# Relative-position attention: q and k parts staged by 24-row transfers of two heads in place of a repeated source

## The chip, the cores and the metric

One core of a Trainium2 chip. The metric is the time of one execution on the device in microseconds (us). Engines: PE (matmuls; PEld is its weight load), DVE, ACT, POOL, and SP, which here only issues DMAs and waits. 16 DMA engines move data between DRAM and the on-chip memory (128 partitions).

## The reference

Two layers, each `x + s * g` with `s` an attention and `g` a gate from a feed-forward net. The part that matters is the attention of the first layer, over 4 batches of 512 tokens, 16 heads of 8 elements:

```
q, k, v = heads(xn @ Wq.T), heads(xn @ Wk.T), heads(xn @ Wv.T)      # (4, 16, 512, 8)
rp = heads(sinusoids @ Wr.T)                                        # (16, 1023, 8)
AC = einsum('bhid,bhjd->bhij', q + u_bias, k)
BD = rel_shift(einsum('bhid,hjd->bhij', q + v_bias, rp))
out = softmax((AC + BD) / sqrt(8)) @ v
```

## The kernel before

A pair is one batch and one head; there are 64. The products of q with k and with rp are taken in bf16 at nearly fp32 precision: each operand is split into three bf16 parts, and one matmul contracts over 72 rows (8 elements x 3 parts of q x 3 parts of k), so that q's rows have to stand three times in the 72 partitions and k's rows shifted by one part each time.

Start: q + v_bias (`qv`), q + u_bias (`qu`) and k are projected for all batches, split into parts by ACT, DVE and POOL (`part1`, `rest`, `part2`, `part3`) in the tile `parts` (which lies in `arena`), and SP stores them to DRAM as `qv_parts`, `qu_parts` and `k_parts` (L334 to L340), one transfer for a batch and operand, with k's first two parts once more. `rp` goes the same way into `rp_st` (L326, L331). Then come the feed-forward net of the first layer on PE and ACT and, between its matmuls, the raw position scores of the first AHEAD = 4 pairs (the lead stage). ACT's first gate waits for all part stores (L641), because `raw_sb` reuses their room.

Attention stage, one turn a pair n. PE makes the raw position scores of pair n + 4 (`raw`, L1156: 5 chunks of 512 columns from `qv_st` and `rp_st`), ACT and DVE copy them to `raw_sb` (L638, L869; two buffers, one for even and one for odd pairs), SP stores them as a window of 1280 KB to DRAM (`store_window`, L374) and loads an earlier one back skewed by one column a row (`load_window`, L384, 1024 KB in rows of 2 KB, into `bd`), which does the relative shift. For pair n itself PE makes the scores (L1202) from `qu_st` and `k_st`, DVE adds the window (L879), POOL shifts (L495), PE transposes (L1211), ACT takes exponentials (L657), PE multiplies by v (L1225) and collects two heads at a time (L1235).

All transfers of this stage are issued by SP in one written order; an issue that has to wait holds all behind it. For pair n: `load_quk(n+2)`, `load_window(n+2)` (after the store of that pair has landed), `load_qv(n+6)` (after PE's raw matmuls of pair n+4), `store_window(n+4)` (after the copies of its last two chunks). `qv_st` has two slots of a pair, `qu_st` and `k_st` three. The source of a q load is built by hand:

```
return bass.AP(at.tensor, at.offset, [[0, SPLITS], [L, SPLITS * DH], [1, L]])
```

that is 3 repeats (step 0) x 24 rows of 512 elements, read from DRAM `(batch, head, d, part, n)`.

Of the kernel before, what the change touches and what calls it, by code (L numbers as in the profile page):

```python
# [11 lines left out]
BF16 = mybir.dt.bfloat16  # L12
# [15 lines left out]
SLOTS = 2 * SPLITS - 1  # L28
ROWS = SPLITS * SPLITS * DH

PAIRS = NB * H
# [4 lines left out]
BD_RING = 3  # L36
ST_RING = 3
T_LAG = 2
# [50 lines left out]
def build(nc, w, Wq, Wk, Wv, Wr, u_bias, v_bias, w_gate, w_up, w_down,  # L89
          Wqkv, bqkv, Wproj, bproj, Wr1, Wi, Wo, c_small, c_place, out):  # L90
    ctx = ExitStack()
    with ctx:
        def sb(name, shape, dt=F32):
            return ctx.enter_context(nc.sbuf_tensor(name, shape, dt))

        def sem(name):
            return ctx.enter_context(nc.semaphore(name))


        qv_parts = nc.dram_tensor("qv_parts", (NB, H, DH, SPLITS, L), BF16, kind="Internal").ap()  # L100
        qu_parts = nc.dram_tensor("qu_parts", (NB, H, DH, SPLITS, L), BF16, kind="Internal").ap()
        k_parts = nc.dram_tensor("k_parts", (NB, H, DH, SLOTS, L), BF16, kind="Internal").ap()
        rp_parts = nc.dram_tensor("rp_parts", (DH, SLOTS, H, 2 * L), BF16, kind="Internal").ap()
# [26 lines left out]
        rp_st = sb("rp_st", [P, H, 2 * L], BF16)  # L130
        qu_st = sb("qu_st", [P, ST_RING, L], BF16)
        qv_st = sb("qv_st", [P, 2, L + 2], BF16)
        k_st = sb("k_st", [P, ST_RING, L], BF16)
        v_ext = sb("v_ext", [P, 2, TPB, H, VS])
# [5 lines left out]
        qkv = arena[:, 0:T * QKVR].rearrange("p (t c) -> p t c", t=T)  # L140
        rest = sb("rest", [P, 2, L])
        work = sb("work", [P, 7680])

        def area(at, *shape):
            n = int(np.prod(shape))
            names = "abcd"[:len(shape)]
            return work[:, at:at + n].rearrange(f"p ({' '.join(names)}) -> p {' '.join(names)}",
                                                **dict(zip(names, shape)))
# [44 lines left out]
        ld_qv = [sem(f"ld_qv{i}") for i in range(2)]  # L193
        ld_quk = [sem(f"ld_quk{i}") for i in range(ST_RING)]
        window_out = [sem(f"window_out{i}") for i in range(2)]
# [27 lines left out]
        def raw_bank(g):  # L223
            return B(6) if g < AHEAD * CHUNKS else B(4 + g % 2)
# [21 lines left out]

        rests = [rest[:, 0, :], rest[:, 1, :], area(4096, L), area(4096 + L, L), area(3584, L)]
        th = area(2560, 3, L)
# [60 lines left out]
        def _(sp):  # L309
# [24 lines left out]
            for b in range(NB):  # L334
                for kind, scr in enumerate((qv_parts, qu_parts, k_parts)):
                    after_part3(sp, 3 * b + kind)
                    sp.dma_start(scr[b].rearrange("h d s n -> (h d) s n")[:, 0:SPLITS],  # L337
                                 parts[:, kind, b]).then_inc(parts_out[b], 16)
                sp.dma_start(k_parts[b].rearrange("h d s n -> (h d) s n")[:, SPLITS:],
                             parts[:, 2, b, 0:SPLITS - 1]).then_inc(parts_out[b], 16)  # L340

            def q_rows(scr, n):

                at = scr[n // H, n % H]
                return bass.AP(at.tensor, at.offset, [[0, SPLITS], [L, SPLITS * DH], [1, L]])

            def load_qv(n):

                if n % H == 0:
                    sp.wait_ge(parts_out[n // H], 64)  # L350
                if n >= 2:
                    sp.wait_ge(S["raw_done"], CHUNKS * (n - 1))
                sp.dma_start(qv_st[0:ROWS, n % 2, 0:L],  # L353
                             q_rows(qv_parts, n)).then_inc(ld_qv[n % 2], 16)

            def load_quk(n):

                slot = n % ST_RING
                if n % H == 0:
                    sp.wait_ge(parts_out[n // H], 64)  # L360
                if n >= ST_RING:
                    sp.wait_ge(S["scored"], TPB * (n - ST_RING + 1))
                sp.dma_start(qu_st[0:ROWS, slot, :], q_rows(qu_parts, n)).then_inc(ld_quk[slot], 16)
                for r in range(SPLITS):
                    rows = slice(r * SPLITS * DH, (r + 1) * SPLITS * DH)
                    sp.dma_start(k_st[rows, slot, :], k_parts[n // H, n % H, :, r:r + SPLITS]).then_inc(ld_quk[slot], 16)

# [21 lines left out]
            load_quk(0)  # L389
            load_quk(1)  # L390
            for n in range(AHEAD):
                load_qv(n + 2)
                store_window(n)
                if n >= 2:
                    load_window(n - 2)
            for n in range(PAIRS):
                if n + 2 < PAIRS:
                    load_quk(n + 2)
                if n + 2 < PAIRS:
                    load_window(n + 2)  # L400
                if n + AHEAD + 2 < PAIRS:
                    load_qv(n + AHEAD + 2)
                if n + AHEAD < PAIRS:
                    store_window(n + AHEAD)

            for i in range(TPB):
# [6 lines left out]
        def _(pool):  # L413
            pool.memset(eps_col[:, :], EPS).then_inc(S["init"], 1)
            pool.memset(b_row[:, 3 * D:QKVR], 0.0).then_inc(S["init"], 1)
            pool.memset(qv_st[:, :, L:], 0.0).then_inc(S["init"], 1)
            pool.dma_start(b_row[:, 0:3 * D], bqkv.partition_broadcast(P)).then_inc(in_b1, 16)
# [140 lines left out]
        def _(act):  # L558
# [81 lines left out]
            for b in range(NB):  # L640
                act.wait_ge(parts_out[b], 64)  # L641
            for j in range(3 * NB):
# [446 lines left out]
        def _(pe):  # L1089
# [52 lines left out]
            def raw(g):  # L1142

                n, c = divmod(g, CHUNKS)
                h = n % H
                if c == 0:
                    pe.wait_ge(ld_qv[n % 2], 16 * (n // 2 + 1))
                    if n in (0, 3):
                        pe.wait_ge(ld_rp[n // 3], 48)
                if g < AHEAD * CHUNKS:  # L1150
                    if g:
                        after_raw_out(pe, g - 1)
                elif g >= AHEAD * CHUNKS + 2:
                    after_raw_out(pe, g - 2)
                for at, width, q, e in PIECES[c]:
                    ins = pe.matmul(raw_bank(g)[:, at:at + width], qv_st[0:ROWS, n % 2, q:q + P], rp_st[0:ROWS, h, e:e + width],  # L1156
                                    start=True, stop=True)
                ins.then_inc(S["raw_done"], 1)
# [36 lines left out]
            def scores(U):  # L1195

                n, i = divmod(U, TPB)
                if i == 0:
                    pe.wait_ge(ld_quk[n % ST_RING], 64 * (n // ST_RING + 1))
                if U >= 2:  # L1200
                    pe.wait_ge(S["summed"], U - 1)
                pe.matmul(B(U % 2), qu_st[0:ROWS, n % ST_RING, i * P:(i + 1) * P], k_st[0:ROWS, n % ST_RING, :],  # L1202
                          start=True, stop=True).then_inc(S["scored"], 1)
# [170 lines left out]
```

## Time and profile before

| | |
|---|---|
| median of 3 runs | 768.78 us (768.7 to 772.02) |
| the profiled execution | 769.82 us, span 768.0 us from the first to the last instruction |
| mean granted PE clock | 0.827 of full speed |
| busy share of the span | PE 73%, DVE 52%, ACT 45%, POOL 35% |
| DMA | 71174 packets, 180.43 MB, mean 235 GB/s |

A busy share is a mean over stages with different limits. The chain that ended last is followed back from the last instruction to whatever released each step; a wait is put down to what came last. A DMA share is the mean busy share of the 16 DMA engines: 0.50 can be eight engines all the time, or all of them half of it. Only issues of a DMA stand under SP; its transfer runs on after that.

### The profile page before, as it was taken

What the parts mean: (1) busy time and instruction counts of PE and PEld (TensorE: products, weight loads), DVE (VectorE), ACT (ScalarE), POOL (GpSimd) and SP (SyncE); (2) the same over time, 40 slices, a digit from 0 to 9 for tenths busy, and PEclk for the clock granted to TensorE, in tenths of its full rate; (3) what the DMA queues carried; (4) which work ended last, traced back from release to release, by engine and by line L of the source; (5) the groups of instructions that cost most, each with busy time, mean ns of one, the idle gap of its engine ahead of it and who ended that gap; (6) DMA issues with size and microseconds to landing.
All of it is one profiled execution on the core that took longest, in us unless ns stands there. A gap on an engine that the chain in (4) does not pass through costs nothing.

```text
span 768.0 us, 10412 instructions
## 1 busy us (share of the span) xinstructions
PE 557.9 (73%) x3261; PEld 340.4 (44%) x3261; DVE 401.3 (52%) x970; ACT 343.0 (45%) x671; POOL 270.6 (35%) x365
## 2 busy tenths in 40 slices
PE   2753867777778887777777878888887797484564
PEld 0431644444445454544454545555555454242332
DVE  2653345444445444444444444444554444889976
ACT  1563345544445445444544445444554454561232
POOL 2464004333333332333333232323333334157442
PEclk9775799988988888889988887777888889798577
DMA  8382379888888888888888888888888880000000
GB/s 214 129 307 82 144 261 352 301 305 296 313 300 294 305 313 302 297 309 308 301 287 304 291 304 288 297 312 312 301 296 310 320 274 9 1 0 0 15 14 27
DMA packets 71174, 180.43 MB, mean 235 GB/s; under 512 B 5120, under 2 KB 27136, under 8 KB 62856
## 3 DMA queue, kind: packets, MB, share of 16 engines
q1 hardware_dynamic: 69648, 178.80, 65.3%
q10 hardware_dynamic: 1376, 0.70, 0.3%
q0 software_dynamic: 96, 0.26, 0.3%
q8 instruction: 27, 0.44, 0.3%
q14 instruction: 27, 0.22, 0.1%
HBM read 87.73 MB, written 92.01 MB: 234 GB/s over the span
## 4 chain that ended last, share of the span: by engine, by line
DMA 46%; PE 21%; DVE 12%; ACT 9%; SPq 6%; issue 5%; POOL 1%; ACTq 0%; POOLq 0%; DVEq 0%
DMA windows<-arena 43%; PE bank L1235 5%; SPq L353 4%; PE bank L1211 4%; PE bank L1156 4%; ACT work L665 2%; ACT work L657 2%; DVE v_ext L1019 2%; PE bank L1177 2%; DVE xn L1035 2%; DMA k_parts<-arena 2%; DMA work<-in_c_place 1%; PE bank L1167 1%; SPq L337 1%; ACT arena L638 1%
## 5 line engine op out<-in xcount | busy, mean ns | idle before, releaser
L495 POOL TENSOR_SCALAR work<-work,s_max 128x512 f32<-128x512 f32 x256 | 178.0, 696 | 396.0 <-DVE s_max L879 395.8
L638 ACT ACTIVATE arena<-bank 128x512 f32<-128x512 f32 x200 | 120.3, 602 | 240.9 <-DMA windows<-arena 189.8
L1156 PE MATMUL bank<-rp_st,qv_st 72*128 72x128 bf16 (+2 forms) x768 | 130.4, 283 | 110.8 <-ACT arena L638 65.5
L1211 PE MATMUL bank<-small,work 128*128 128x128 f32 x1024 | 178.4, 303 | 13.6 <-ACT work L657 11.9
L657 ACT ACTIVATE work<-bank 128x512 f32<-128x512 f32 x256 | 151.1, 607 | 55.1 <-PE bank L1211 52.6
L879 DVE CUSTOM_DVE_ANT_0 work<-bank,arena 128x512 f32<-128x512 f32 x172 | 117.7, 686 | 102.6 <-PE bank L1202 102.4
L1211 PEld LDWEIGHTS bank<-small,work 128*128 128x128 f32 x1024 | 141.4, 158 | 58.3 <-issue 36.2
L1156 PEld LDWEIGHTS bank<-rp_st,qv_st 72*128 72x128 bf16 x768 | 65.1, 111 | 203.9 <-ACT arena L638 76.6
L869 DVE COPY arena<-bank 128x512 f32<-128x512 f32 x120 | 82.9, 691 | 124.5 <-PE bank L1156 124.4
L1202 PE MATMUL bank<-k_st,qu_st 72*128 72x512 bf16 x256 | 108.3, 423 | 1.2 <-DVE s_max L879 1.2
L1225 PE MATMUL bank<-work,v_ext 128*32 128x512 f32 x512 | 91.8, 800 | 0.7 <-ACT work L657 0.7
L879 DVE CUSTOM_DVE_ANT_0 work<-bank,w_nat 128x512 f32<-128x512 f32 x84 | 57.5, 686 | 51.9 <-PE bank L1202 51.9
L1235 PEld LDWEIGHTS bank<-small,work 128*128 128x128 f32 x256 | 44.0, 258 | 1.6 <-ACT work L665 1.6
L1235 PE MATMUL bank<-small,work 128*128 128x18 f32 x256 | 42.9, 306 | 0.7 <-ACT work L665 0.7
L1295 PE MATMUL bank<-w_nat,xnT 128*128 128x512 f32 x64 | 34.7, 692 | 7.1 <-DVE xn L1035 6.4
L1202 PEld LDWEIGHTS bank<-k_st,qu_st 72*128 72x128 bf16 x256 | 27.3, 107 | 14.8 <-issue 9.3
L728 ACT ACTIVATE work<-bank,work 128x128 f32<-128x128 f32 x64 | 18.3, 370 | 26.9 <-PE bank L1295 26.5
L838 DVE SCALAR_TENSOR_TENSOR work<-work,bank 128x512 f32<-128x512 f32 x12 | 8.2, 683 | 36.8 <-ACT work L624 36.8
L1295 PEld LDWEIGHTS bank<-w_nat,xnT 128*128 128x128 f32 x64 | 13.9, 229 | 25.9 <-issue 16.2
L1167 PE MATMUL bank<-xn,w_nat 128*128 128x512 f16 x48 | 18.1, 526 | 6.3 <-POOL xn L453 6.3
L879 DVE DVE_READ_ACCUMULATOR2_ANT s_max<- 128x1 f32 x256 | 21.2, 83 | 0.0
L665 ACT ACTIVATE work<-bank 128x512 f32<-128x512 f32 x32 | 18.9, 592 | 2.9 <-PE bank L1225 2.9
(149 smaller groups left out, 470.4 us busy)
## 6 DMA issues: line engine op xcount, KB each, us to landing
windows<-arena SPq DMA_DIRECT2D x64, 1280.0 KB, 11.5
arena<-windows SPq DMA_DIRECT2D x43, 1024.0 KB, 11.2
w_nat<-windows SPq DMA_DIRECT2D x21, 1024.0 KB, 11.2
qv_st<-qv_parts SPq DMA_DIRECT2D x64, 72.0 KB
qu_st<-qu_parts SPq DMA_DIRECT2D x64, 72.0 KB
k_st<-k_parts SPq DMA_DIRECT2D x192, 24.0 KB
rp_st<-rp_parts SPq DMA_DIRECT2D x3, 624.0 KB
qv_parts<-arena SPq DMA_DIRECT2D x4, 384.0 KB, 4.2
```

The costliest lines, as they stand in the source:

```text
L495: pool.tensor_scalar(s_sb[:, U % 4, :], s_sb[:, U % 4, :], -1.0, s_max[:, U % 8:U % 8 + 1], ALU.mult, ALU.add).then_inc(S["shifted"], 1)
L638: act.activation(raw_spot(g), raw_bank(g), ACT.Copy).then_inc(S["raw_act"], 1)
L657: act.activation(probT[:, n % 2, :, i * P:(i + 1) * P], B(2 + U % 2).rearrange("p (c q) -> p c q", c=TPB), ACT.Exp, scale=SCALE).then_inc( ...
L665: act.activation(o_sb[:, n // 2 % 2, :], B(6), ACT.Copy).then_inc(S["o_out"], 1)
L869: dve.tensor_copy(raw_spot(g), raw_bank(g)).then_inc(S["raw_dve"], 1)
L879: dve.tensor_tensor_reduce(s_sb[:, U % 4, :], B(U % 2), bd[n % BD_RING][:, i, :], -1.0, BIG, ALU.add, ALU.min, s_max[:, U % 8:U % 8 + 1]). ...
L1156: ins = pe.matmul(raw_bank(g)[:, at:at + width], qv_st[0:ROWS, n % 2, q:q + P], rp_st[0:ROWS, h, e:e + width], start=True, stop=True)
L1202: pe.matmul(B(U % 2), qu_st[0:ROWS, n % ST_RING, i * P:(i + 1) * P], k_st[0:ROWS, n % ST_RING, :], start=True, stop=True).then_inc(S["scor ...
L1211: ins = pe.transpose(B(2 + U % 2)[:, c * P:(c + 1) * P], s_sb[:, U % 4, c * P:(c + 1) * P], ident)
L1225: ins = pe.matmul(B(6)[c * VS:(c + 1) * VS, :], v_ext[:, b % 2, c, h, :], probT[:, n % 2, c, :], start=(n % 2 == 0), stop=(n % 2 == 1))
L1235: ins = pe.matmul(B(7)[:, i * OW:(i + 1) * OW], o_sb[:, g % 2, i * P:(i + 1) * P], pick, start=True, stop=True)
L1295: ins = pe.matmul(moe_bank(k)[:, a, :], xnT[:, t * P:(t + 1) * P], wc[:, 4 * a:4 * a + 4, :].rearrange("p e c -> p (e c)"), start=True, st ...
```

## The change

The parts in DRAM get the order (batch, d, part, head, n), so that for one d and part the rows of neighbouring heads follow each other. Part stores go out one part at a time: 3 for qv, 3 for qu, 5 for k in each batch. Loads are made for two heads (GROUP) at a time: for each of the three blocks of 24 partitions one transfer for qv, one for qu and one for k. `qv_st`, `qu_st` and `k_st` have two slots of two pairs. `load_qv` moves behind `store_window`, in odd turns; `load_quk` is issued in even turns. The tile `rest` goes; its two rows use the second half of `v_ext`, which is filled later. PE waits for loads at even pairs alone.

```diff
-        qv_parts = nc.dram_tensor("qv_parts", (NB, H, DH, SPLITS, L), BF16, kind="Internal").ap()
+        qv_parts = nc.dram_tensor("qv_parts", (NB, DH, SPLITS, H, L), BF16, kind="Internal").ap()
...
-        qu_st = sb("qu_st", [P, ST_RING, L], BF16)
-        qv_st = sb("qv_st", [P, 2, L + 2], BF16)
-        k_st = sb("k_st", [P, ST_RING, L], BF16)
+        qu_st = sb("qu_st", [P, 2, GROUP, L], BF16)
+        qv_st = sb("qv_st", [P, 2, GROUP, L + 2], BF16)
+        k_st = sb("k_st", [P, 2, GROUP, L], BF16)
...
-        rests = [rest[:, 0, :], rest[:, 1, :], area(4096, L), area(4096 + L, L), area(3584, L)]
+        v_room = v_ext[:, 1].rearrange("p c h d -> p (c h d)")
+        rests = [v_room[:, 0:L], v_room[:, L:2 * L], area(4096, L), area(4096 + L, L), area(3584, L)]
...
-                    sp.dma_start(scr[b].rearrange("h d s n -> (h d) s n")[:, 0:SPLITS],
-                                 parts[:, kind, b]).then_inc(parts_out[b], 16)
-                sp.dma_start(k_parts[b].rearrange("h d s n -> (h d) s n")[:, SPLITS:],
-                             parts[:, 2, b, 0:SPLITS - 1]).then_inc(parts_out[b], 16)
+                    for s in range(SLOTS if kind == 2 else SPLITS):
+                        sp.dma_start(scr[b, :, s].rearrange("d h n -> h d n"),
+                                     parts[:, kind, b, s % SPLITS]).then_inc(parts_out[b], 16)
...
+            def load_qv(g):
+
+                b, h = divmod(GROUP * g, H)
+                if h == 0:
+                    sp.wait_ge(parts_out[b], 16 * PARTS_OUT)
+                if g >= 2:
+                    sp.wait_ge(S["raw_done"], CHUNKS * GROUP * (g - 1))
                 for r in range(SPLITS):
                     rows = slice(r * SPLITS * DH, (r + 1) * SPLITS * DH)
-                    sp.dma_start(k_st[rows, slot, :], k_parts[n // H, n % H, :, r:r + SPLITS]).then_inc(ld_quk[slot], 16)
+                    sp.dma_start(qv_st[rows, g % 2, :, 0:L],
+                                 qv_parts[b, :, :, h:h + GROUP].rearrange("d s h n -> (d s) h n")).then_inc(ld_qv[g % 2], 16)
+
+            def load_quk(g):
+
+                b, h = divmod(GROUP * g, H)
+                if h == 0:
+                    sp.wait_ge(parts_out[b], 16 * PARTS_OUT)
+                if g >= 2:
+                    sp.wait_ge(S["scored"], TPB * GROUP * (g - 1))
+                for r in range(SPLITS):
+                    rows = slice(r * SPLITS * DH, (r + 1) * SPLITS * DH)
+                    sp.dma_start(qu_st[rows, g % 2].rearrange("a h n -> a (h n)"),
+                                 qu_parts[b, :, :, h:h + GROUP].rearrange("d s h n -> (d s) (h n)")).then_inc(ld_quk[g % 2], 16)
+                    sp.dma_start(k_st[rows, g % 2].rearrange("a h n -> a (h n)"),
+                                 k_parts[b, :, r:r + SPLITS, h:h + GROUP].rearrange("d s h n -> d s (h n)"))\
+                        .then_inc(ld_quk[g % 2], 16)
...
             load_quk(0)
-            load_quk(1)
             for n in range(AHEAD):
-                load_qv(n + 2)
                 store_window(n)
+                if n % GROUP == 1:
+                    load_qv((n + 3) // GROUP)
                 if n >= 2:
                     load_window(n - 2)
+            load_quk(1)
             for n in range(PAIRS):
-                if n + 2 < PAIRS:
-                    load_quk(n + 2)
+                if n % GROUP == 0 and n + 2 * GROUP <= PAIRS and n >= GROUP:
+                    load_quk(n // GROUP + 1)
                 if n + 2 < PAIRS:
                     load_window(n + 2)
-                if n + AHEAD + 2 < PAIRS:
-                    load_qv(n + AHEAD + 2)
                 if n + AHEAD < PAIRS:
                     store_window(n + AHEAD)
+                if n % GROUP == 1 and n + AHEAD + 3 < PAIRS:
+                    load_qv((n + AHEAD + 3) // GROUP)
```

## Rows read from the trace of the kernel before

**Rows 1.** The page: busy tenths of the DMA engines in 40 slices of the span.
```profile
DMA  8382379888888888888888888888888880000000
```
**Rows 2.** The page: the chain that ended last, shares by line.
```profile
DMA windows<-arena 43%; PE bank L1235 5%; SPq L353 4%; PE bank L1211 4%; PE bank L1156 4%; ACT work L665 2%; ACT work L657 2%; DVE v_ext L1019 2%; PE bank L1177 2%; DVE xn L1035 2%; DMA k_parts<-arena 2%; DMA work<-in_c_place 1%; PE bank L1167 1%; SPq L337 1%; ACT arena L638 1%
```
**Rows 3.** The chain in order of time: start us, us, what.
```profile
122.38 11.47 DMA windows<-arena
...
310.50 11.37 DMA windows<-arena
...
325.89 1.47 SPq L353
...
585.83 10.99 DMA windows<-arena
...
602.12 0.75 SPq L353
```
**Rows 4.** Timeline of SP's issues: start us, us of the issue, line, what.
```profile
315.86 2.94 SPq L353 DMA_DIRECT2D qv_st<-qv_parts  x1
318.91 0.76 SPq L374 DMA_DIRECT2D windows<-arena  x1
...
619.88 0.34 SPq L374 DMA_DIRECT2D windows<-arena  x1
```
**Rows 5.** Waits from 130 to 620 us: us in total, times, longest us.
```profile
ACT arena L638 <- DMA windows<-arena: 185.7, 52, 5.1
...
PEld bank L1156 <- DMA qv_st<-qv_parts: 64.3, 31, 2.7
```
**Rows 6.** Windows from:to: us, busy of five engines, PE clock, DMA share, GB/s.
```profile
32.80:34.80 2.00, 2.00 (x7) 0.81 (x5) 1.27 (x3) 1.95 (x4) 1.16 (x1) 1.00 0.51 163
...
52.00:53.00 1.00, 0.18 (x1) 0.14 (x2) 0.00 (x0) 0.00 (x0) 1.00 (x2) 0.50 1.04 419
...
68.60:69.60 1.00, 0.15 (x2) 0.15 (x3) 0.96 (x3) 0.80 (x2) 0.00 (x0) 0.50 0.07 23
...
81.20:82.40 1.20, 1.20 (x7) 1.20 (x7) 0.00 (x0) 0.00 (x0) 0.00 (x0) 0.50 0.18 77
...
104.00:105.50 1.50, 1.05 (x11) 0.81 (x9) 0.37 (x1) 0.42 (x1) 0.00 (x0) 1.00 1.04 403
...
116.62:619.88 503.26, 400.54 (x2583) 251.50 (x2584) 236.64 (x619) 236.51 (x442) 166.38 (x242) 0.84 0.85 304
...
299.50:302.00 2.50, 2.00 (x16) 0.79 (x15) 1.72 (x5) 1.55 (x3) 1.43 (x3) 1.00 0.96 339
...
303.50:306.00 2.50, 0.84 (x8) 0.56 (x6) 0.71 (x3) 0.90 (x2) 1.39 (x2) 1.00 0.95 393
```
**Rows 7.** DMA issues, KB, us to landing: stores issued at 76.57, 116.62; result stores.
```profile
windows<-arena SPq DMA_DIRECT2D x1, 1280.0 KB, 6.4
...
windows<-arena SPq DMA_DIRECT2D x1, 1280.0 KB, 8.6
...
out<-x SPq DMA_DIRECT2D x4, 256.0 KB, 2.3
```
**Rows 8.** Issues by tile: ns min/median/max of one issue.
```profile
L353 SPq DMA_DIRECT2D qv_st<-qv_parts x64: 700/1545/3233, 55.5 to 602.1; - x64
...
L363 SPq DMA_DIRECT2D qu_st<-qu_parts x64: 717/732/2255, 59.0 to 625.0; - x64
...
L366 SPq DMA_DIRECT2D k_st<-k_parts x192: 651/969/1764, 61.3 to 628.1; - x192
```
**Rows 9.** Part stores: SP's timeline, durations (ns), the chain, ACT's wait.
```profile
42.57 7.09 SPq L337 DMA_DIRECT2D qv_parts<-arena  x1
...
L337 SPq DMA_DIRECT2D k_parts<-arena x4: 320/599/794, 37.9 to 53.5; - x4
...
54.31 11.56 DMA k_parts<-arena
...
ACT L624 <- DMA k_parts<-arena: 15.0, 1, 15.0
```

More of the change, by code:

```diff
@@ L29 @@
 ROWS = SPLITS * SPLITS * DH
+PARTS_OUT = 2 * SPLITS + SLOTS
 PAIRS = NB * H
@@ L36 @@
 BD_RING = 3
-ST_RING = 3
+GROUP = 2
 T_LAG = 2
@@ L97, in sem @@
             return ctx.enter_context(nc.semaphore(name))
-        qv_parts = nc.dram_tensor("qv_parts", (NB, H, DH, SPLITS, L), BF16, kind="Internal").ap()
-        qu_parts = nc.dram_tensor("qu_parts", (NB, H, DH, SPLITS, L), BF16, kind="Internal").ap()
-        k_parts = nc.dram_tensor("k_parts", (NB, H, DH, SLOTS, L), BF16, kind="Internal").ap()
+        qv_parts = nc.dram_tensor("qv_parts", (NB, DH, SPLITS, H, L), BF16, kind="Internal").ap()
+        qu_parts = nc.dram_tensor("qu_parts", (NB, DH, SPLITS, H, L), BF16, kind="Internal").ap()
+        k_parts = nc.dram_tensor("k_parts", (NB, DH, SLOTS, H, L), BF16, kind="Internal").ap()
         rp_parts = nc.dram_tensor("rp_parts", (DH, SLOTS, H, 2 * L), BF16, kind="Internal").ap()
@@ L140, in build @@
         qkv = arena[:, 0:T * QKVR].rearrange("p (t c) -> p t c", t=T)
-        rest = sb("rest", [P, 2, L])
         work = sb("work", [P, 7680])
@@ L193, in build @@
         ld_qv = [sem(f"ld_qv{i}") for i in range(2)]
-        ld_quk = [sem(f"ld_quk{i}") for i in range(ST_RING)]
+        ld_quk = [sem(f"ld_quk{i}") for i in range(2)]
         window_out = [sem(f"window_out{i}") for i in range(2)]
@@ L336, in _ @@
                     after_part3(sp, 3 * b + kind)
-                    sp.dma_start(scr[b].rearrange("h d s n -> (h d) s n")[:, 0:SPLITS],
-                                 parts[:, kind, b]).then_inc(parts_out[b], 16)
-                sp.dma_start(k_parts[b].rearrange("h d s n -> (h d) s n")[:, SPLITS:],
-                             parts[:, 2, b, 0:SPLITS - 1]).then_inc(parts_out[b], 16)
-            def q_rows(scr, n):
-                at = scr[n // H, n % H]
-                return bass.AP(at.tensor, at.offset, [[0, SPLITS], [L, SPLITS * DH], [1, L]])
@@ L347, in load_qv @@
[L347 to L363, printed above, removed]
+                    for s in range(SLOTS if kind == 2 else SPLITS):
+                        sp.dma_start(scr[b, :, s].rearrange("d h n -> h d n"),
+                                     parts[:, kind, b, s % SPLITS]).then_inc(parts_out[b], 16)
@@ L415, in _ @@
             pool.memset(b_row[:, 3 * D:QKVR], 0.0).then_inc(S["init"], 1)
-            pool.memset(qv_st[:, :, L:], 0.0).then_inc(S["init"], 1)
+            pool.memset(qv_st[:, :, :, L:], 0.0).then_inc(S["init"], 1)
             pool.dma_start(b_row[:, 0:3 * D], bqkv.partition_broadcast(P)).then_inc(in_b1, 16)
@@ L640, in _ @@
             for b in range(NB):
-                act.wait_ge(parts_out[b], 64)
+                act.wait_ge(parts_out[b], 16 * PARTS_OUT)
             for j in range(3 * NB):
@@ L1145, in raw @@
                 h = n % H
+                slot = n // GROUP % 2
+                if c == 0 and n % GROUP == 0:
+                    pe.wait_ge(ld_qv[slot], 16 * SPLITS * (n // (2 * GROUP) + 1))
                 if c == 0:
-                    pe.wait_ge(ld_qv[n % 2], 16 * (n // 2 + 1))
                     if n in (0, 3):
@@ L1155, in raw @@
                 for at, width, q, e in PIECES[c]:
-                    ins = pe.matmul(raw_bank(g)[:, at:at + width], qv_st[0:ROWS, n % 2, q:q + P], rp_st[0:ROWS, h, e:e + width],
+                    ins = pe.matmul(raw_bank(g)[:, at:at + width], qv_st[0:ROWS, slot, n % GROUP, q:q + P], rp_st[0:ROWS, h, e:e + width],
                                     start=True, stop=True)
@@ L1197, in scores @@
                 n, i = divmod(U, TPB)
-                if i == 0:
-                    pe.wait_ge(ld_quk[n % ST_RING], 64 * (n // ST_RING + 1))
+                slot = n // GROUP % 2
+                if i == 0 and n % GROUP == 0:
+                    pe.wait_ge(ld_quk[slot], 32 * SPLITS * (n // (2 * GROUP) + 1))
                 if U >= 2:
                     pe.wait_ge(S["summed"], U - 1)
-                pe.matmul(B(U % 2), qu_st[0:ROWS, n % ST_RING, i * P:(i + 1) * P], k_st[0:ROWS, n % ST_RING, :],
+                pe.matmul(B(U % 2), qu_st[0:ROWS, slot, n % GROUP, i * P:(i + 1) * P],
+                          k_st[0:ROWS, slot, n % GROUP, :],
                           start=True, stop=True).then_inc(S["scored"], 1)
```

## The prediction

> **What bounds the kernel now.** I read the strip of busy tenths first: from the seventh of 40 slices to the 33rd the 16 DMA engines are busy eight or nine tenths of the time [rows 1]. That is the attention stage, the part that the change works on. Then the chain that ended last: the store of a window (`windows<-arena`) alone is 43% of the span [rows 2]. In order of time the chain goes from one such store to the next but one, because `raw_sb` has two buffers: a store lands after some 11.4 us, then ACT may evacuate the raw scores of the pair after next, PE runs the rest of that pair, SP spends an issue on `qv_st`, and the next store follows [rows 3]. The return path from landing to the issue at L353 is 4.0 us at 310.50 (lands 321.87, issue 325.89) and 5.3 us at 585.83 (lands 596.82, issue 602.12). From the store at 122.38 (pair 5) to the last at 619.88 (pair 63) [rows 3, 4] there are 58 pairs in 497.5 us: 8.58 us a pair.
>
> The waits say the same from the engines' side: ACT waits 185.7 us for window stores, and PE's weight loads 64.3 us for `qv_st` [rows 5], a transfer of 72 KB. SP once sits 2.94 us in that one issue, and the store behind it goes out 3 us later than it might [rows 4].
>
> Why are the engines not at ten tenths, then, if transfers are what everyone waits for? Because they are loaded unevenly. In the lead stage a window store with only one `qv_st` load ahead of it leaves, at its end, a DMA share of 0.18 (the stretch from 81.20) [rows 6]: 2.9 of 16 engines still at work while the others have finished. The store itself is split evenly over 128 rows, so those three had something else to do: the one q load. Its source begins with a dimension of 3. A load of 24 rows alone (`rp_st`) gives 0.51 (from 32.80) [rows 6], 8.2 engines.
>
> So I add up one pair on an engine of the three. Rates per busy engine are GB/s over 16 times the share [rows 6]: stores 393/(16 x 0.95) = 25.9 (303.50), window loads 403/(16 x 1.04) = 24.2 (104.00) or, with others in the way, 339/(16 x 0.96) = 22.1 (299.50), rows of 1 KB 23/(16 x 0.07) = 20.5 (68.60). Store 80 KB: 3.17 us. Load 64 KB: 2.71 to 2.97. qv and qu, 144 KB over 3 engines, 48 KB: 2.40. k, 72 KB over 8 engines like the other 24-row load, 9 KB: 0.45. Sum 8.73 to 8.99 us, against 8.58 measured: within 5%, as near as a share of 0.07 lets one read. Three engines are busy all the time and set the pace. The same sum is 6.6 us where only k is added and 6.1 on the remaining eight. The mean of these would be a share of 0.78, where 0.85 is seen (from 116.62) [rows 6]; so packets take longer in the crowd than the sum has it, which I keep for the range.
>
> The Trainium skill ("DMA: Bandwidth & Descriptors", section "Why a DMA increments its semaphore by 16 and not by 1") says that a transfer runs on the largest number of engines up to 16 that divides the sizes of the slowest dimension of both its sides. This gives 3 for the repeated source and 8 for 24 rows from a source whose slowest dimension is the 8 of `d`, as `rp_st` and `k_st` have it; the shares of 0.18 and 0.51 agree.
>
> **The change, part by part.** *q loads.* The repeated source becomes three transfers of 24 merged rows for each of qv and qu, two heads at a time. Bytes are the same (72 KB a pair each); only the spread changes. How many engines 24 merged rows take is not in the trace of before; the nearest row is the other 24-row load, 8 engines, and the far bound is 16. With 8: qv in 1 KB rows 9 KB, 0.45 us; qu, now in 2 KB rows like the window loads, 9 KB at 24.2, 0.38; k, 2 KB rows too, 0.38. With store 3.17 and load 2.97: 7.35 us on the busiest engine. With 16: 6.94. Below that, with loads at 24.2, 6.68. I take 8 engines, as the nearest row, and 7.4 us a pair, a little over the sum because now eight engines have to line up and not three.
>
> By the same section 24 merged rows would run on 12 engines, and the sum would be 7.07 us a pair, 19 us less over the stage than the 7.4 that I take; no run here shows it yet.
>
> Does anything else stop at more than 7.4? The return loop: a store lands in 6.4 us with a q load ahead of it and 8.6 with a window load ahead [rows 7]; plus 4.0 to 5.3 of return path, without L353's issue, which now stands behind the store: 12.6 to 13.9 us for two pairs, 6.3 to 7.0 a pair. Under 7.4. PE is busy 400.54 of 503.26 us (from 116.62) [rows 6], 6.83 us a pair at a granted clock of 0.84: under 7.4 too, but near. Both say that little is won below 7.
>
> *SP's issues.* Per two pairs SP now issues 2 qv, 2 qu, 6 k; after, 3 + 3 + 3. At the shortest durations of now, 0.65 to 0.72 us [rows 8], nine take 6.2 us, plus two stores and two window loads at most 0.8 each, 3.2: 9.4 of 14.8 us, so it is hidden under the transfers. But they come in a lump: at even pairs three qv, three qu and three k stand between one store and the next window load. That load is wanted two pairs after its issue, and that covers 6.2 us; without the cover DVE's `add_scores` would be late next. PE's wait for `qv_st` goes: the load for a pair is issued at least three pairs ahead, where it was two. I count no separate gain for it, since it is a symptom of the three engines.
>
> *Part stores at the start.* 16 stores become 44, each 128 rows of 1 KB in place of 3 and 2 KB. Bytes stay 4 x 1408 KB, 352 KB an engine: at 419/(16 x 1.04) = 25.2 GB/s (from 52.00) [rows 6] 14.3 us, at 20.5 for 1 KB rows 17.6. These stores are on the path: the last one lands 11.56 us after its issue at 54.31, and ACT waits 15.0 us for it [rows 9]. So +3.3 us; not below 0, since no byte is saved. From above: 28 more issues at a median of 0.60 us are 16.8, of which the 7.09 us that SP already loses in one blocked issue [rows 9] cover a part: +9.7.
>
> *Nothing:* `rests` in half of `v_ext` in place of a tile of its own (same operations, and POOL clears `v_ext` only behind all parts); fewer semaphore waits on PE; the memset of `qv_st`'s pad, eight columns a row and not four, at the very start.
>
> **Sum.** The profiled execution took 769.8 us, 1.8 more than its span and 1.0 more than the median; I forecast for it. 58 pairs x (8.58 - 7.40) = 68.4 us off, 3.3 on: 769.8 - 68.4 + 3.3 = 704.7, as a forecast of the median 704. A change of under 0.5% (3.8 us) can't be told from none here.
>
> **Rivals.**
> *The mixed rate is the limit.* A pair moves 2520 KB. When loads and stores overlap, 339 GB/s were seen (from 299.50) [rows 6]; at that rate 7.6 us a pair is the floor, and with PE or the return loop adding a few tenths 8.0: 769.8 - 58 x 0.58 + 3.3 = 739. For it: the missing 0.07 of the share. Against: 393 and 403 GB/s in other stretches.
> *Deeper.* Spread over 12 or more engines, queues run empty and the return loop sets the pace at 6.7 us: 769.8 - 58 x 1.88 + 3.3 = 664. For it: landings of 6.4 us in the lead stage. Against: PE's 6.83 us.
> *Slower: SP's lump.* An issue of `qv_st` takes 1.55 us at the median and up to 3.2 [rows 8]. If that is the price of such a transfer, and not of a full queue on three engines, nine issues plus 3.2 us set the pair. The point from which it decides is (17.16 - 3.2)/9 = 1.55 us each; at 1.9 the pair takes 10.15 us: 769.8 + 58 x 1.57 + 3.3 = 864. Against: the same issue at its shortest is 0.70.
> *Start-up pays per transfer.* If each of 28 more part stores costs what a store of 256 KB takes to land at the end, 2.3 us [rows 7], that is 64 us: 766, no change. Against: between 52 and 53 us all engines were busy at 419 GB/s, so stores overlap. Beside it, the same page of the Trainium skill ("Rules for kernel authors") says that many small transfers should be merged and that under 64 KB one mostly pays overhead, which speaks against 24 to 48 KB loads too; the row at 52 us disagrees for stores, and no row shows the loads.
> *The spread is not what it seems*, and the pair stays at 8.5 us or so: 769.8 - 5 + 3.3 = 768.
>
> **Chances.** Forecast (7.1 to 7.7 a pair, 687 to 722) 0.58; mixed rate 0.16; deeper 0.12; slower by SP 0.08; start-up per transfer 0.02; no change in the spread 0.04. Faster is the first three, 0.86; same the last two but a little, 0.05; slower 0.09. The range leaves out the slow and unchanged cases (0.14) and the ends of two others: low 668 (6.8 a pair), high 748 (8.15 a pair).
>
> **What would show it.** Stores in the middle landing in 8 to 10 us, not 11.5; stores of the same buffer some 14.8 us apart, not 17.2; a DMA share of 0.93 or more in the attention stage, without dips to 0.2 to 0.4 once a pair; no PE wait for `qv_st`; SP's issues at L353 near 0.7 us. The last part store landing near 69 us. Wrong if the store still lands after 11 us with all engines evenly busy (mixed rate), if SP never rests (lump), or if PE waits for nothing and its clock sets the pair.

## The result and the profile after

| | before | after |
|---|---|---|
| median | 769.1 us (768.7 to 772.02, 4 runs) | 695.32 us (692.03 to 698.89, 4 runs) |
| ratio | | 0.9059 [0.9013, 0.9105] |
| profiled execution, its span | 769.82, 768.0 us | 692.03, 690.2 us |
| store of pair 5 goes out at | 122.38 us | 124.94 us |
| last store (pair 63) goes out at | 619.88 us | 544.37 us |
| us a pair between them | 8.58 | 7.23 |

9.4% faster, inside the range of 668 to 748 and 9 us under the forecast of 704. The whole gain lies in the 58 pairs between the two stores: 497.5 us became 419.4, 78.1 off. The start got 2.6 us longer, and what follows the last store went from 148.1 to 145.8 us, 2.3 shorter: -78.1 + 2.6 - 2.3 = -77.8, the difference of the spans.

The page of the kernel after: the busy tenths of the DMA engines, the chain by line, and the landing of the window stores.

```profile
DMA  8377247999999899999999999899999920000001
...
DMA windows<-arena 37%; PE bank L1217 5%; PE bank L1160 5%; SPq L339 4%; PE bank L1241 3%; DVE arena L871 2%; PE bank L1231 2%; DVE v_ext L1021 2%; PE bank L1181 2%; DVE xn L1037 2%; ACT arena L640 2%; DMA x<-in_L_attn_w 2%; PE bank L1207 2%; ACT work L667 2%; ACT work L659 1%
...
windows<-arena SPq DMA_DIRECT2D x64, 1280.0 KB, 10.1
```

Against [rows 1] the eights of the attention stage are nines. The window store is still the longest item of the chain, 37% where it was 43% [rows 2]: the loop is the same one, with a shorter transfer in it.

Windows of the kernel after (columns as in [rows 6]): the attention stage, then two moments of the lead stage.

```profile
124.94:545.00 420.06, 364.56 (x2556) 230.16 (x2552) 234.23 (x611) 229.92 (x436) 162.78 (x239) 0.88 0.98 359
94.20:94.60 0.40, 0.40 (x6) 0.40 (x6) 0.40 (x1) 0.00 (x0) 0.00 (x0) 1.00 0.69 236
92.00:93.50 1.50, 1.50 (x13) 1.34 (x12) 0.58 (x2) 0.98 (x2) 0.00 (x0) 1.00 0.97 341
```

The DMA share of the stage is 0.98 where it was 0.85, and 359 GB/s where it was 304 [rows 6]. The second line answers to the 0.18 from 81.20: with the q loads alone at work the share is 0.69, 11 of 16 engines and not 2.9.

The times of the single packets in the two traces say it more plainly. From 200 to 500 us of the kernel before, fewer than three packets are in transit at once for 0.1% of the time, exactly three for 5.0%, and three to eight for 22%: while the other engines run dry, three go on. In the kernel after, three to eight are in transit for 2.3% of the time.

The chain of the kernel after in order of time (start us, us, what):

```profile
66.77 2.30 DMA k_parts<-arena
...
124.94 8.54 DMA windows<-arena
139.54 8.82 DMA windows<-arena
...
310.74 10.15 DMA windows<-arena
```

A window store still releases ACT for the pair after next, but it lands after 10.1 us at the median of all 64 (4.5 to 11.6), where the kernel before has a median of 11.5, and the next store of the same buffer follows after 14.6 us (124.94 to 139.54), where two pairs took 17.2.

Waits of the kernel after, from 130 to 545 us (us in total, times, longest us):

```profile
ACT arena L640 <- DMA windows<-arena: 120.5, 44, 5.0
...
PEld bank L1160 <- ACT arena L640: 69.5, 58, 3.6
```

ACT's 185.7 us (of 490) became 120.5 (of 415), and no row has `qv_st` any more, where PE's weight loads waited 64.3 us for it [rows 5].

SP's timeline of the kernel after, two pairs (start us, us, line, what):

```profile
296.08 0.33 SPq L375 DMA_DIRECT2D windows<-arena  x1
296.51 1.38 SPq L351 DMA_DIRECT2D qv_st<-qv_parts  x3
...
300.88 0.67 SPq L365 DMA_DIRECT2D k_st<-k_parts  x1
301.65 0.39 SPq L385 DMA_DIRECT2D arena<-windows  x1
303.02 0.35 SPq L375 DMA_DIRECT2D windows<-arena  x1
305.81 0.36 SPq L385 DMA_DIRECT2D w_nat<-windows  x1
310.74 0.33 SPq L375 DMA_DIRECT2D windows<-arena  x1
311.42 2.74 SPq L351 DMA_DIRECT2D qv_st<-qv_parts  x3
...
318.60 0.43 SPq L375 DMA_DIRECT2D windows<-arena  x1
```

The lump of nine load issues stands between the first store and the first window load, and here it is 5.0 us long (296.51 to 301.55). SP issues nothing from 306.2 to 310.7, and the stores stand 6.9 and 7.7 us apart. The next lump takes 6.6 us (311.42 to 318.00), and the window load and the store at 318.60 follow straight behind it, 1.5 us after the last copy that this store needs. Over the 28 full lumps of the stage the median is 5.4 us (4.9 to 7.0). In 9 of 29 cases the store goes out straight behind the lump and 0.4 to 3.2 us after its copies, 12.4 us in all; in the other 20 the lump is hidden.

### The profile page after: what moved, and what is told of

The parts are those of the page before. It is cut to its first block, busy times and chain, and to the rows that moved or that the text cites. A ratio compares the mean times of both kernels' runs of the same rounds, so it can differ in the third digit from the quotient of the medians.

```text
span 690.2 us, 10345 instructions
## 1 busy us (share of the span) xinstructions
PE 526.0 (76%) x3261; PEld 323.7 (47%) x3261; DVE 402.1 (58%) x970; ACT 339.8 (49%) x671; POOL 269.9 (39%) x365
## 4 chain that ended last, share of the span: by engine, by line
DMA 39%; PE 25%; DVE 16%; ACT 7%; SPq 7%; issue 5%; POOL 1%; ACTq 0%; POOLq 0%; DVEq 0%
DMA windows<-arena 37%; PE bank L1217 5%; PE bank L1160 5%; SPq L339 4%; PE bank L1241 3%; DVE arena L871 2%; PE bank L1231 2%; DVE v_ext L1021 2%; PE bank L1181 2%; DVE xn L1037 2%; ACT arena L640 2%; DMA x<-in_L_attn_w 2%; PE bank L1207 2%; ACT work L667 2%; ACT work L659 1%
## 5 line engine op out<-in xcount | busy, mean ns | idle before, releaser
L640 ACT ACTIVATE arena<-bank 128x512 f32<-128x512 f32 x200 | 121.0, 606 | 174.1 <-DMA windows<-arena 120.5
L1217 PE MATMUL bank<-small,work 128*128 128x128 f32 x1024 | 171.6, 294 | 10.6 <-ACT work L659 9.3
L1160 PE MATMUL bank<-rp_st,qv_st 72*128 72x128 bf16 (+2 forms) x768 | 124.4, 273 | 70.7 <-ACT arena L640 55.2
L1217 PEld LDWEIGHTS bank<-small,work 128*128 128x128 f32 x1024 | 135.3, 152 | 53.1 <-POOL work L497 21.3
L1160 PEld LDWEIGHTS bank<-rp_st,qv_st 72*128 72x128 bf16 x768 | 61.8, 107 | 154.9 <-ACT arena L640 81.9
L1207 PE MATMUL bank<-k_st,qu_st 72*128 72x512 bf16 x256 | 104.0, 406 | 0.0
L1231 PE MATMUL bank<-work,v_ext 128*32 128x512 f32 x512 | 85.1, 744 | 0.7 <-ACT work L659 0.7
L1241 PEld LDWEIGHTS bank<-small,work 128*128 128x128 f32 x256 | 35.1, 213 | 1.6 <-ACT work L667 1.6
L1241 PE MATMUL bank<-small,work 128*128 128x18 f32 x256 | 34.8, 271 | 0.7 <-ACT work L667 0.7
## 6 DMA issues: line engine op xcount, KB each, us to landing
windows<-arena SPq DMA_DIRECT2D x64, 1280.0 KB, 10.1
```

The source lines that it names most:

```text
L640: act.activation(raw_spot(g), raw_bank(g), ACT.Copy).then_inc(S["raw_act"], 1)
L1207: pe.matmul(B(U % 2), qu_st[0:ROWS, slot, n % GROUP, i * P:(i + 1) * P], k_st[0:ROWS, slot, n % GROUP, :], start=True, stop=True).then_inc ...
L1217: ins = pe.transpose(B(2 + U % 2)[:, c * P:(c + 1) * P], s_sb[:, U % 4, c * P:(c + 1) * P], ident)
L1231: ins = pe.matmul(B(6)[c * VS:(c + 1) * VS, :], v_ext[:, b % 2, c, h, :], probT[:, n % 2, c, :], start=(n % 2 == 0), stop=(n % 2 == 1))
L1241: ins = pe.matmul(B(7)[:, i * OW:(i + 1) * OW], o_sb[:, g % 2, i * P:(i + 1) * P], pick, start=True, stop=True)
```

## The experiments

All times by the same measure; "pair" is the time from the store of pair 5 to that of pair 63, over 58.

| run | median us | ratio to before | pair us | store of pair 5 |
|---|---|---|---|---|
| e1_before_split | 735.84 | 0.9542 [0.9477, 0.9607] | 7.98 | 119.36 |
| e2_after_repeat | 782.64 | 1.0149 [1.0095, 1.0203] | 8.63 | 127.89 |
| e3_before_order | 757.21 | 0.9833 [0.9782, 0.9884] | 8.37 | 118.07 |
| e9_split_order | 749.94 | 0.9778 [0.9713, 0.9844] | 8.04 | 127.55 |
| e4_after_8 | 725.53 | 0.9414 [0.9358, 0.9471] | 7.69 | 131.62 |
| e8_after_one_head | 755.22 | 0.9820 [0.9758, 0.9882] | 8.22 | 126.14 |
| e7_after_noqk | 625.61 | 0.8133 [0.8058, 0.8208] | 6.05 | 125.22 |
| e6_after_sd | 684.12 | 0.8899 [0.8846, 0.8953] | 7.06 | 123.13 |
| e5_after_sd_act | 676.95 | 0.8806 [0.8758, 0.8853] | 7.08 | 114.19 |

The theory: three engines carried the q loads and set the pace; spreading them is the gain. The first rival: SP's issues, and where they stand in its order, are the gain.

**The spread alone (e1).** In the kernel before, each q load becomes three transfers of 24 merged rows, still one pair at a time.

```diff
-                at = scr[n // H, n % H]
-                return bass.AP(at.tensor, at.offset, [[0, SPLITS], [L, SPLITS * DH], [1, L]])
+                return scr[n // H, n % H].rearrange("d s n -> (d s) n")
...
-                sp.dma_start(qv_st[0:ROWS, n % 2, 0:L],
-                             q_rows(qv_parts, n)).then_inc(ld_qv[n % 2], 16)
+                for rows in blocks():
+                    sp.dma_start(qv_st[rows, n % 2, 0:L], q_rows(qv_parts, n)).then_inc(ld_qv[n % 2], 16)
```

(`blocks()` gives the three blocks of 24 partitions; `qu_st` is loaded in the same way.)

> The kernel before with one edit: each q load, whose source repeats threefold, becomes three transfers of 24 rows; one pair at a time, layout and order as before. Spread theory (three DMA engines carried the repeated loads and set 8.58 us a pair): 7.2 to 7.6 us a pair, 690 to 715 us, since spread is all that the gain needs. Rival, layout theory (the gain comes from rows of 2 KB, loads of two heads at a time and fewer blocked issues): most of the gain is missing, over 740 us; nine issues a pair on SP might even make it slower.

Measured: 735.84 us, between the two. SP's timeline of this run, one pair and the next store:

```profile
302.38 0.39 SPq L388 DMA_DIRECT2D w_nat<-windows  x1
302.82 1.27 SPq L357 DMA_DIRECT2D qv_st<-qv_parts  x3
304.20 0.45 SPq L378 DMA_DIRECT2D windows<-arena  x1
304.70 2.70 SPq L367 DMA_DIRECT2D qu_st<-qu_parts  x3
307.44 2.38 SPq L370 DMA_DIRECT2D k_st<-k_parts  x3
309.92 0.39 SPq L388 DMA_DIRECT2D arena<-windows  x1
310.36 1.28 SPq L357 DMA_DIRECT2D qv_st<-qv_parts  x3
311.74 1.07 SPq L378 DMA_DIRECT2D windows<-arena  x1
```

SP never rests: from one store to the next there are 11 issues in 7.5 us. Its issues are 28% of the chain and window stores only 12%. The spread gives 8.58 - 7.98 = 0.60 of the 1.35 us a pair; then SP is the limit, and the rest needs fewer issues.

**The change without the spread (e2).** The two-head kernel with the repeated source back, in three transfers for qv and qu of two heads in place of six.

```diff
-                    sp.dma_start(qv_st[rows, g % 2, :, 0:L],
-                                 qv_parts[b, :, :, h:h + GROUP].rearrange("d s h n -> (d s) h n")).then_inc(ld_qv[g % 2], 16)
+                for j in range(GROUP):
+                    at = qv_parts[b, :, :, h + j]
+                    sp.dma_start(qv_st[0:ROWS, g % 2, j, 0:L],
+                                 bass.AP(at.tensor, at.offset, [[0, SPLITS], [H * L, SPLITS * DH], [1, L]]))\
+                        .then_inc(ld_qv[g % 2], 16)
```

> The changed kernel with the threefold repeated source put back for qv (one transfer for each of the two heads) and qu (one transfer for both); layout, grouping and order stay as changed. Spread theory: three engines again carry 48 KB of q a pair beside their share of the windows, 8.5 to 8.9 us a pair, 755 to 790 us. Layout theory: it stays under 720 us.

Measured: 782.64 us, as the theory had it. A window of e2 (columns as in [rows 6]), then SP's timeline:

```profile
300.00:400.00 100.00, 77.24 (x491) 48.38 (x492) 44.62 (x117) 45.10 (x85) 30.55 (x45) 0.80 0.83 298
```

```profile
298.56 0.33 SPq L378 DMA_DIRECT2D windows<-arena  x1
...
300.50 4.19 SPq L363 DMA_DIRECT2D qu_st<-qu_parts  x1
304.73 5.20 SPq L368 DMA_DIRECT2D k_st<-k_parts  x3
...
310.53 0.43 SPq L378 DMA_DIRECT2D windows<-arena  x1
```

With only six load issues for two pairs, the order of the change and its deeper buffers, the pair takes 8.63 us and the share of 200 to 500 us is 0.83. Exactly three packets are in transit for 9.6% of that time and fewer for 0.1%. Without the spread nothing of the gain is left.

But e2 doesn't lose by the engines alone. Its six issues take 10.0 us at the median, longer than the nine of the kernel after, and the store follows straight behind them in 28 of 29 cases; SP's issues are 24% of e2's chain. So the run shows that the spread is needed. It doesn't separate three full engines from an SP that is held up in the issues of such loads. That the lump is not the whole of it can be read from e8 below: its lump is longer still (10.9 us) and its pair shorter (8.22).

**The order alone (e3), and the order with the spread (e9).** `load_qv` behind `store_window` in the kernel before; e9 has e1's edit as well.

```diff
-                if n + AHEAD + 2 < PAIRS:
-                    load_qv(n + AHEAD + 2)
                 if n + AHEAD < PAIRS:
                     store_window(n + AHEAD)
+                if n + AHEAD + 2 < PAIRS:
+                    load_qv(n + AHEAD + 2)
```

> The kernel before with one edit: in the loop over pairs the load of qv is issued behind the store of the window and not ahead of it. Spread theory: three engines still set the pace, 8.5 us a pair, 761 to 772 us. Rival, issue theory (the issue of the qv load at L353, 4% of the chain that ended last, holds the store behind it): the chain's 31 us go in good part, 738 to 752 us.

Measured: 757.21 us, between the two expectations and in neither. Waits of e3 from 200 to 500 us:

```profile
PEld bank L1156 <- DMA qv_st<-qv_parts: 97.8, 32, 4.4
PE bank L1156 <- DMA qv_st<-qv_parts: 67.2, 31, 3.5
```

The 12 us gained fit a store that no longer stands behind a blocked issue [rows 4]. The three engines stay the fullest: from 200 to 500 us there are never fewer than three packets in transit, and exactly three for 5.5% of the time. What is late next is the q load: 38% of e3's chain is `DMA qv_st<-qv_parts`, where [rows 2] have the store.

> The kernel before with both edits made alone so far: q loads as three transfers of 24 rows, one pair at a time, and the load of qv issued behind the store of the window. Theory of SP's issues (nine short issues a pair keep SP busy without a rest, wherever they stand): 7.7 to 8.0 us a pair, 718 to 738 us. Rival, order theory (three qv issues ahead of each store are what the first split lacked): 7.2 to 7.5 us a pair, 690 to 708 us.

Measured: 749.94 us, above both expectations and 14 us slower than e1 by the medians. In the two profiled executions (742.64 and 736.96 us) the pair is only 0.06 us longer, 3 us over the stage. The store of pair 5 is 8.2 us later, and 4.7 of these stand before the first store (78.53 against 73.79), where both programs are the same. So the new order neither won nor lost much. Waits of e9 from 200 to 500 us:

```profile
PEld bank L1160 <- DMA qv_st<-qv_parts: 95.7, 32, 5.9
PE bank L1160 <- DMA qv_st<-qv_parts: 66.1, 29, 5.0
```

Here too PE waits for `qv_st`; in e1 the same two rows are 40.1 and 15.8 us. I had not thought of the depth of `qv_st`: with two slots of one pair the load is issued two pairs ahead, and behind a store of 1280 KB it comes too late here. With the two-pair slots of the change the same order costs PE nothing. So order and depth seem to go together, and neither e3 nor e9 can price the order by itself; no run had the new order with the issues of before and a deeper `qv_st`, so that the depth is argued and not shown.

**Fewer engines (e4).** A fourth, unused part in `qv_parts` and `qu_parts` keeps the 24 rows from being merged, so that the source has `d` = 8 outermost as k's has.

```diff
-        qv_parts = nc.dram_tensor("qv_parts", (NB, DH, SPLITS, H, L), BF16, kind="Internal").ap()
+        qv_parts = nc.dram_tensor("qv_parts", (NB, DH, SPLITS + 1, H, L), BF16, kind="Internal").ap()
...
-                                 qv_parts[b, :, :, h:h + GROUP].rearrange("d s h n -> (d s) h n")).then_inc(ld_qv[g % 2], 16)
+                    for j in range(GROUP):
+                        sp.dma_start(qv_st[rows, g % 2, j, 0:L], qv_parts[b, :, 0:SPLITS, h + j]).then_inc(ld_qv[g % 2], 16)
```

> The changed kernel with qv and qu in DRAM padded by an unused fourth part, so that the 24 rows can no longer be merged and have d (8) as their slowest dimension, as k's have; qv is loaded one head a transfer, six for a group. If 24 merged rows ran on 12 engines and the busiest engine sets the pace: 0.28 us a pair more, 16 us, about 711 us (703 to 722). If merged rows run on 8 engines as well, or if only the mean over the 16 engines counts: within 4 us of the changed kernel's 695.

Measured: 725.53 us, just above the expected range; the pair 7.69. Exactly eight packets are in transit for 3.6% of 200 to 500 us, against 0.9% in the kernel after. The direction is the theory's, the size is not clean: qv has six issues instead of three, and one takes 0.65 us at the median where the merged one takes 0.40. That is 6 x 0.65 - 3 x 0.40 = 2.7 us more of SP for two pairs from qv alone, and the chain has 16% of SP's issues where the changed kernel has 7%. The run says that 8 engines with these issues are dearer, not how much of it is the engines.

**Twice the issues (e8).** The changed kernel with every two-head load cut into two one-head loads: 18 issues for two pairs, the same bytes and buffers. Rows of qu and k are 1 KB again instead of 2 KB.

```diff
-                    sp.dma_start(qv_st[rows, g % 2, :, 0:L],
-                                 qv_parts[b, :, :, h:h + GROUP].rearrange("d s h n -> (d s) h n")).then_inc(ld_qv[g % 2], 16)
+                    for j in range(GROUP):
+                        sp.dma_start(qv_st[rows, g % 2, j, 0:L],
+                                     qv_parts[b, :, :, h + j].rearrange("d s n -> (d s) n")).then_inc(ld_qv[g % 2], 16)
```

(qu and k are cut in the same way.)

> The changed kernel with one edit: every load of two heads becomes two loads of one head, 18 short transfers for two pairs in place of 9; layout, spread, order and slots as changed. Theory of SP's issues (the first split of the kernel before reached only 7.98 us a pair because SP, with nine short issues a pair, never rests): 7.7 to 8.2 us a pair, 722 to 752 us. Rival (rows of 2 KB, or the order of the loads, make the difference): qu and k are slower by their row size alone, under 7.45 us a pair, under 710 us.

Measured: 755.22 us, 3 us above the expected range. SP's timeline of e8:

```profile
308.13 0.33 SPq L375 DMA_DIRECT2D windows<-arena  x1
308.51 3.47 SPq L352 DMA_DIRECT2D qv_st<-qv_parts  x6
...
319.03 0.68 SPq L367 DMA_DIRECT2D k_st<-k_parts  x1
319.81 0.39 SPq L385 DMA_DIRECT2D w_nat<-windows  x1
320.31 0.43 SPq L375 DMA_DIRECT2D windows<-arena  x1
320.83 0.38 SPq L385 DMA_DIRECT2D arena<-windows  x1
324.83 0.33 SPq L375 DMA_DIRECT2D windows<-arena  x1
```

The lump is now 11.2 us long (10.9 at the median), and the store behind it goes out 12.2 us after the one before; the copies that it waits for had ended at 317.5. Then comes a short gap of 4.5 us. SP is not full over the two pairs, but the store behind the lump goes out late in 26 of 30 cases, and 0.99 us a pair go. By the rates of the prediction the shorter rows are an estimated 2 x (0.45 - 0.38) = 0.14 of this. This is the mechanism of the slower rival: real, and with nine issues hidden in two cases of three.

**No loads at all (e7).** The changed kernel without the loads of qv, qu and k from the third group on; all later pairs are computed from the data of the first four, so the output is not the attention asked for.

```diff
             def load_qv(g):
+                if g >= 2:
+                    return
```

(The same stands in `load_quk`, and PE waits for the first loads alone.)

> The changed kernel without the loads of qv, qu and k from the third group of two pairs on; the slots keep the first four pairs, so that the results of the later pairs are of other data. Theory that packet time on the DMA engines is the bound at 7.23 us a pair (share 0.98): the windows alone are 3.17 + 2.97 us an engine, and the return path or PE take over, 6.4 to 6.9 us a pair, 648 to 680 us. Rival, that PE or the return path already set 7.2: within 1% of 695 us.

Measured: 625.61 us, below the range of the first expectation; the pair 6.05. Windows of e7, then one of the kernel after:

```profile
200.00:300.00 100.00, 93.85 (x754) 61.55 (x751) 68.17 (x179) 67.35 (x127) 47.76 (x70) 0.99 1.02 392
300.00:400.00 100.00, 92.13 (x717) 60.11 (x716) 65.55 (x172) 64.70 (x122) 45.91 (x68) 0.97 1.00 386
```

```profile
200.00:300.00 100.00, 84.02 (x619) 53.69 (x617) 56.45 (x148) 54.25 (x104) 38.86 (x58) 0.91 0.99 359
```

The DMA share is 1.0 with window stores and loads alone. Their two terms in the prediction, 3.17 + 2.97 = 6.14 us, are met within 0.1. So the transfers fill the engines even here. But PE is busy for 92 to 94 us of 100 too, and a store's landing, 7.9 us at the median, with the prediction's return path of 4.0 makes 11.9 of the 12.1 us for two pairs: which of the three sets the pace of e7 isn't told. What e7 does show is that none of them held the kernel after at 7.23, and that the loads, with their issues, still cost 1.18 us a pair there.

**k's rows merged as well (e6), and part stores on two queues (e5).** All parts in DRAM, those of `rp` too, get the order (part, d), so that k's 24 rows merge as well. In e5 the part stores of the last batch are issued by ACT, just before it waits for all of them.

```diff
-        k_parts = nc.dram_tensor("k_parts", (NB, DH, SLOTS, H, L), BF16, kind="Internal").ap()
+        k_parts = nc.dram_tensor("k_parts", (NB, SLOTS, DH, H, L), BF16, kind="Internal").ap()
...
-                                 k_parts[b, :, r:r + SPLITS, h:h + GROUP].rearrange("d s h n -> d s (h n)"))\
+                                 k_parts[b, r:r + SPLITS, :, h:h + GROUP].rearrange("s d h n -> (s d) (h n)"))\
```

> The changed kernel with the parts in DRAM in the order (part, d) and not (d, part), for q, k and rp, and the 72 rows in the tiles likewise: now the 24 rows of k's and rp's loads merge as well and take as many engines as q's. Spread theory: the issue of k's load falls from 0.67 to some 0.4 us, the busiest engine loses 0.13 us a pair, 0 to 8 us in the stage; rp's loads, which hold the part stores back at the start, end some 3 us earlier: 684 to 693 us against 695. Rival: the mean over 16 engines is the bound and the start hangs on SP's issues: within 3 us of 695.

Measured: 684.12 us, the pair 7.06. By the terms of the prediction k on 12 engines in place of 8 is 0.38 - 0.25 = 0.13 us; 0.17 came. The issue of a k load fell as well. By tile, ns min/median/max, e6 and then the kernel after:

```profile
L365 SPq DMA_DIRECT2D k_st<-k_parts x96: 354/373/1411, 70.1 to 536.5; - x96
```

```profile
L365 SPq DMA_DIRECT2D k_st<-k_parts x96: 664/676/1184, 70.5 to 548.6; - x96
```

So e6 moves the spread and SP's lump at once. With the lump shorter, the stores held behind it fell from 9 of 29 to 2, and their delay from 12.4 to 4.2 us, 0.14 us a pair at most. Either could be most of the 0.17, and which of them gave it is not settled.

```diff
+            for b in range(NB - 1):
+                store_parts(sp, b)
...
+            store_parts(act, NB - 1)
```

(`store_parts` holds the loop of the part stores of one batch.)

> As the run with order (part, d), and the part stores of the last batch are issued by ACT, which waits idle at that point, in place of SP. If SP's issues at 0.63 us each (44 of them) set the end of the part stores: 11 x 0.63 = 7 us of issue leave SP's list, the last part store lands 4 to 6 us earlier, and the run is 3 to 6 us faster than the one without this edit, 679 to 690 us. If the transfers themselves set it: within 2 us of the one without.

Measured: 676.95 us (676.04 to 679.22), 7.2 under e6 on the same chip: more than expected, and the best version found. The pair stays at 7.08; the start gives it: pair 5's store goes out at 114.19 instead of 123.13, and the last part store lands at 62.58 instead of 68.81. ACT's wait for the part stores, e5 and then the kernel after:

```profile
ACT L630 <- DMA k_parts<-arena: 12.8, 1, 12.8
```

```profile
ACT L626 <- DMA k_parts<-arena: 19.4, 1, 19.4
```

In e6 the same wait is 19.1 us.

## Why the prediction was right, point by point

*Three engines set the pace.* Right: without the spread all of the gain is gone (e2), with only the spread 4.6% are gained (e1), and of the 16 engines as many as three go on when the others run dry (the packets in transit before, in e2 and in e3). What e2 leaves open is how much of its loss goes by way of SP's longer issues.

*7.4 us a pair.* The size was off: 7.23. It was put together as 7.35 for 8 engines and a little for lining up. The merged rows run on more: 0.69 of 16 is 11 (94.20); and in e6, where k's rows are merged too, exactly twelve packets are in transit for 2.9% of 200 to 500 us and fewer for 1.5%. The Trainium skill ("DMA: Bandwidth & Descriptors", section "Why a DMA increments its semaphore by 16 and not by 1") makes it 12; both agree with that and not with 8. With 12 in place of 8 engines for q the terms of the sum give 7.07, so a pair takes 0.16 more than the fullest engine's sum; the stores held behind SP's lump, at most 12.4/58 = 0.21 us a pair, are large enough for that. 58 x (7.40 - 7.232) is 9.7 us, and with 0.7 at the start and 2.3 behind the last store it is the whole 12.7 us between 704.7 and the profiled 692.0.

*PE and the return loop say that little is won below 7.* Refuted by e7 (6.05). The 8.6 us of landing that the loop was given is not fixed: in e7 the median is 7.9. PE's 6.83 us a pair fell to 364.56/58 = 6.3 in the kernel after and to 0.93 x 6.05 = 5.6 in e7: its busy time held stretches at a lower granted clock (mean 0.84 before, 0.97 to 0.99 in e7).

*SP's nine issues are hidden.* Right in the main: an issue at L351 takes 0.40 us at the median where 0.65 to 0.72 was taken, and the lump 5.4 us instead of 6.2. They are hidden in 20 cases of 29; in the others the next store waits for them. But it is the grouping by two heads that hides them (e8: 18 issues, 8.22 us a pair). The prediction put the whole gain down to the spread; the spread needed the grouping, as e1 shows too. And what the lump delays first is the next store, not DVE's `add_scores`.

*Part stores: +3.3 us, the last landing near 69.* Met in the profiled executions (it landed at 66.77 + 2.30 = 69.07, and pair 5's store is 2.6 us later), but by luck. The start differs by several us between executions of the same instructions: with the part stores of before, ACT waits for them 15.0 us (before), 13.1 (e1), 13.3 (e3) and 17.9 (e9), a mean of 14.8; with those of the change 19.4 (after), 21.3 (e2), 20.4 (e8) and 20.6 (e7), a mean of 20.4. So the term is nearer to 5.6 us, between the two bounds. Nor was the reason the rate of 1 KB rows. SP's timeline of the kernel after:

```profile
57.15 3.16 SPq L339 DMA_DIRECT2D k_parts<-arena  x5
60.36 1.88 SPq L339 DMA_DIRECT2D qv_parts<-arena  x3
62.28 1.88 SPq L339 DMA_DIRECT2D qu_parts<-arena  x3
64.20 3.16 SPq L339 DMA_DIRECT2D k_parts<-arena  x5
```

From 46.24 us on 33 issues of 0.63 us follow each other almost without a gap, and the last store lands 2.3 us after its issue, where it took 11.56 before [rows 9]. The issues had become the limit, which is the mechanism of the upper bound; it cost less than that bound because the 9.3 us of longer landing went at the same time. e5 shows that issues were the limit: with a second engine that issues, the last part store lands 6.2 us sooner than in e6.

*The rivals.* Mixed rate (339 GB/s): refuted by 359 over 420 us of mixed loads and stores. Deeper: not reached by the change; e7's 6.05 shows that the loop would have allowed it. Slower by SP: the mechanism exists, its price per issue did not (0.40, not 1.9). Start-up per transfer: 28 more part stores cost some 5.6 us in all, not 64; the row at 52 us said nothing of stores under 64 KB, since the stores then at work were of 256 and 384 KB. No change in the spread: refuted by the share of 0.98.

## What to carry to other kernels

A DMA share below one beside a chain full of transfers is a reason to look for a moment when only one kind of transfer is left at work: share x 16 there says how many engines carry it, and here the fullest engines set the pace, not the mean. Spreading a transfer by cutting it into several is paid in issues on one in-order queue, so cut and merge in one step: here three times the transfers for a load, but each for two heads, gave 9.4%, and one without the other 4.6% or less. An issue order and the depth of the buffers it fills belong together: with two slots of one pair, a load moved behind a large store came late (e3, e9). And a difference of a few us in the start of two executions shows nothing as long as the same start varies by as much.

## What the runs showed of the hardware that was not expected

The time SP needs to issue a load hangs on the form of its source: with the same bytes and 24 rows, a k load took 0.68 us unmerged and 0.37 merged (median, kernel after and e6). One core's 16 engines moved 386 to 392 GB/s over 100 us stretches of mixed window stores and loads (e7), and 359 with 24-row loads among them. And PE's granted clock was highest where it was busiest among these stretches: 0.97 to 0.99, nearly always the 2.4 GHz level, in e7's with PE busy for 92 to 94 us of 100, against 0.91 with 84 us in the kernel after. Busy time alone doesn't tell the clock: e6 has 0.95 with 80.5 us from 300 to 400, and the kernel after 0.88 with 88.0 us from 400 to 500.
